# Order of the gate-score matmuls, and of the first hidden product, in a mixture-of-experts stage

**Profile.** How to read it: one execution, slowest core, us unless ns; L and a number is a source line. 1 busy time by engine, 2 the same in 40 slices (tenths; PEclk the granted TensorE clock), 3 DMA queues, 4 the chain that set the end, 5 groups by cost and what they waited for, 6 DMA issues and landing times. The chain is left out here.

```text
span 2634.2 us, 26813 instructions
## 1 busy us (share of the span) xinstructions
PE 2348.7 (89%) x9474; PEld 1014.0 (38%) x9474; DVE 1706.3 (65%) x1330; ACT 1057.0 (40%) x1203; POOL 1286.8 (49%) x546
## 2 busy tenths in 40 slices
PE   7987899878998789987768889999988899999998
PEld 3432343322433224332222245454431355555554
DVE  4799999999989999999995635554543411111111
ACT  3445554454544545445432434454432221111211
POOL 0689999999999999999982000000001200000000
PEclk9988999999999999999996699999995899999999
DMA  3211112211122111221112142322413021010110
GB/s 96 47 33 41 32 41 50 56 41 32 41 50 56 41 33 41 48 57 40 32 33 61 48 95 49 88 64 56 95 26 100 2 61 48 25 48 24 38 33 12
DMA packets 43314, 126.06 MB, mean 48 GB/s; under 512 B 11240, under 2 KB 12200, under 8 KB 42792
## 3 DMA queue, kind: packets, MB, share of 16 engines
q1 hardware_dynamic: 43176, 124.32, 19.1%
HBM read 32.99 MB, written 9.50 MB: 16 GB/s over the span
## 5 line engine op out<-in xcount | busy, mean ns | idle before, releaser
L704 POOL TENSOR_TENSOR hc<-hst,bc 128x1024 f32<-128x1024 f32 x384 | 908.6, 2386 | 114.4 <-DVE hst L641 108.4
L641 DVE TENSOR_TENSOR_SCAN hst<-pda,dbu 128x1024 f32<-128x1024 f32 x384 | 875.3, 2280 | 7.7 <-DVE dbu L632 7.5
L495 ACT ACTIVATE pda<-pda,a_neg 128x1024 f32<-128x1024 f32 x384 | 416.1, 1086 | 436.9 <-PE pda L328 433.7
L632 DVE TENSOR_TENSOR dbu<-pdtu,bc 128x1024 f32<-128x1024 f32 x384 | 461.8, 1203 | 57.7 <-PE pdtu L315 57.5
L328 PE MATMUL pda<-pdt,sel 128*128 128x512 f32 x768 | 290.1, 460 | 112.4 <-DVE hst L641 111.3
L315 PE MATMUL pdtu<-pdu,sel 128*128 128x512 f32 x768 | 312.3, 489 | 62.1 <-DVE dbu L632 60.0
L356 PE MATMUL py<-hc,ssum 128*32 128x256 f32 x3072 | 348.5, 526 | 17.2 <-POOL hc L704 16.6
L1672 DVE SCALAR_TENSOR_TENSOR termA<-pA,b,gA 128x1024 f32<-128x1024 f32 x16 | 20.6, 1285 | 462.7 <-PE pB L1537 462.7
L1579 ACT ACTIVATE hid<-ph,b 128x1024 f32<-128x1024 f32 x96 | 107.0, 1114 | 450.8 <-PE ph L1521 450.8
L328 PEld LDWEIGHTS pda<-pdt,sel 128*128 128x128 f32 x768 | 118.9, 195 | 369.6 <-DVE hst L641 273.2
L302 PE MATMUL pz<-xy,wbc 128*128 (+1 forms) x480 | 223.4, 553 | 6.1 <-issue 1.9
(11 more groups left out here) (209 smaller groups left out, 2575.7 us busy)
## 6 DMA issues: line engine op xcount, KB each, us to landing
pdt<-tH SPq DMA_DIRECT2D x48, 256.0 KB, 3.6
pdt<-tL SPq DMA_DIRECT2D x48, 256.0 KB, 4.3
pdu<-spW SPq DMA_DIRECT2D x48, 256.0 KB, 3.7
pdu<-spL SPq DMA_DIRECT2D x48, 256.0 KB, 4.3
stack<-hi SPq DMA_DIRECT2D x64, 128.0 KB, 2.4
stack<-lo SPq DMA_DIRECT2D x64, 128.0 KB, 2.4
gA<-gates_scratch SPq DMA_DIRECT2D x16, 512.0 KB, 4.4
udup<-xy SPq DMA_DIRECT2D x24, 256.0 KB, 4.6
```

Of the source, the lines that this page charges most:

```text
L495: nc.scalar.activation(pda[u % 2][:], pda[u % 2][:], ACT.Exp, scale=a_neg[:, g:g + 1]).then_inc(decay_done, 1)
L632: nc.vector.tensor_tensor(dbu[u % 3][:], pdtu[:], bc[:, k, 0, :], ALU.mult).then_inc(dbu_done, 1)
L641: nc.vector.tensor_tensor_scan(o(hst[u % NH_ST]), o(pda[u % 2]), o(dbu[u % 3]), 0.0, ALU.mult, ALU.add).then_inc(scan_done, 1)
L704: nc.gpsimd.tensor_tensor(hc[u % N_HC][:], hst[u % NH_ST][:], bc[:, k, 1, :], ALU.mult).then_inc(hc_done, 1)
```

**Starting point.**

| what | value |
|---|---|
| device time | 2626.6 us (median of 3) |
| profiled execution: its own time, its span | 2636.03 us, 2634.2 us |
| TensorE busy, share of the span | 2348.7 us, 89% |
| VectorE, ScalarE, GpSimd busy | 65%, 40%, 49% |
| TensorE idle ahead of the first W1 product | 6.4 us, ended by VectorE's L1609 |
| copy of the scores on VectorE (L1612) | 2074.99 us, takes 1.22 us |
| granted clock, 2009.0 to 2012.7 us | 0.50 |
| granted clock, 2033.0 to 2037.0 us | 1.00 |
| granted clock, 2053.8 to 2059.2 us (first W1 product) | 0.50 |
| granted clock, 2059.2 to 2060.3 us | 0.88 |
| granted clock, 2063.0 to 2075.0 us (rest of the scores) | 1.00 |

**Task.**

```python
scores = jnp.einsum('bsd,de->bse', x, gate_w) + gate_b
probs = jax.nn.softmax(scores, axis=-1)
topk_vals, topk_idx = jax.lax.top_k(probs, TOP_K)          # 2 of 4
mask = jnp.sum(jax.nn.one_hot(topk_idx, NUM_EXPERTS, dtype=probs.dtype), axis=-2)
masked = probs * mask
masked = masked / (jnp.sum(masked, axis=-1, keepdims=True) + 1e-09)
h = jax.nn.gelu(jnp.einsum('bsd,edh->ebsh', x, w1) + b1[:, None, None, :], approximate=False)
y = jnp.einsum('ebsh,ehd->ebsd', h, w2) + b2[:, None, None, :]
out = jnp.einsum('bse,ebsd->bsd', masked, y)
```

**Change tried.** The loop over the gate scores takes, for each set of four chunks, the operand tile outermost and the chunk inside it; before, it took both operands chunk by chunk. The first W1 product goes through the six parts with both halves of the tokens inside, and waits for xh, for xl and for the rest in xh[1] just before the parts that need them; before, all waits stood ahead of it.

```diff
-                for c in range(CH):
-                    s, g = divmod(c, CS)
+                for s in range(CH // CS):
                     for i in range(2):
-                        last = nc.tensor.matmul(psc[32 * g:32 * g + 32, s * HALF:(s + 1) * HALF], gw[i][:],
-                                                xy[i][:, c * HALF:(c + 1) * HALF], start=(i == 0), stop=(i == 1))
+                        for g in range(CS):
+                            c = s * CS + g
+                            last = nc.tensor.matmul(psc[32 * g:32 * g + 32, s * HALF:(s + 1) * HALF], gw[i][:],
+                                                    xy[i][:, c * HALF:(c + 1) * HALF], start=(i == 0), stop=(i == 1))
                 last.then_inc(s_sc, 1)
...
+            def first_hidden(b):
+
+                for i, (w, x) in enumerate(PARTS):
+                    if i == 0:
+                        pe.wait_ge(x_high, 2 * b + 1)
+                    elif i == 2:
+                        pe.wait_ge(x_low, b + 1)
+                    elif i == 4:
+                        pe.wait_ge(xB_low, b + 1)
+                    for half in range(2):
+                        last = nc.tensor.matmul(ph[:, half * HALF:(half + 1) * HALF], w[:, 0, 0:128].bitcast(F32R),
+                                                x[:, bass.ds(b * L + half * HALF, HALF)].bitcast(F32R),
+                                                start=(i == 0), stop=(i == len(PARTS) - 1))
+                last.then_inc(h_full, 1)
...
             def body(b, first):
-                pe.wait_ge(x_low, b + 1)
-                pe.wait_ge(xB_low, b + 1)
+                if not first:
+                    pe.wait_ge(x_low, b + 1)
+                    pe.wait_ge(xB_low, b + 1)
                 for n in range(NE):
-                    hidden(b, n)
+                    if first and n == 0:
+                        first_hidden(b)
+                    else:
+                        hidden(b, n)
                     if first and n == 0:
                         scores()
```

**After the run.** The edit hardly moved the run time (-0.48%).

The changed kernel takes 2616.39 us (median of 20 runs, 2599.61 to 2626.69), the kernel before, timed beside it, 2629.44 us (20 runs, 2614.65 to 2640.09): a ratio of 0.9952, 95% interval 0.9936 to 0.9967. By 2629.44 us that interval is 8.7 to 16.8 us.

The account below looks back on a forecast made before the run. TensorE was taken to bound the kernel to the end, with VectorE's copy setting when scores by token start, 13.0 us earlier. 2626.6 - 13.0 = 2613.6, with 0.2 for the clock: 2613.8 us, range 2611.8 to 2617.0.

Parts of the forecast that it names:

- variances of the normalisation: Earlier stage already in the new order, same shapes: half as many instructions take 2.06 us at full clock, 3.80 at half.
- The first product was to end 3 us earlier: First W1 product on TensorE: starts on xh at about 2050.2 us, ends near 2056.1 instead of 2059.2.
- VectorE was to set the start of the scores by token: Four subtractions hold VectorE until 2063.55, then its 1.2 us copy; scores by token start near 2064.9, not 2077.93.
- Everything behind moves with TensorE: Behind the start of scores by token: TensorE stays the bound to the end, so the 13.0 us carry through.
- 0.2 us for the clock: Allowance for the granted clock, set against the 13.0 us gain: 2613.6 becomes 2613.8 us.
- My milder case: Early, broken start holds the clock at half through the second product too, costing about 2 to 5 us of the gain.

**Why the prediction was right in its time, and where its steps failed.**

The prediction was 2613.8 us, a gain of 12.8 us; measured were 2616.39 us and a gain of 13.05 us by the medians of 20 runs each (8.7 to 16.8 us by the interval). The main cause is that the gate scores fell from 15.7 to 3.98 us of TensorE's time, because the matmuls no longer change between 128 and 64 rows (the channels that one matmul sums over) at every step. With that order alone the expert stage was 11.5 us shorter (573.6 against 585.1 us).

- The scores were forecast at 4.1 to 7.6 us, from variances of the normalisation, which have the same shapes and order. They took 3.98 us. At the full clock that they had, 4.1 us was the right size; the reason behind it was not right: I held four neighbouring groups in the order to be what lets them overlap. With the old order and 128 rows in every matmul the scores took 3.6 us, with one operand throughout or with two in turn. What costs is the change of row count: 15 changes before, 3 now. They were also forecast to run partly at half clock; the clock rose just before they began, and the second product ended 14.2 us into the stage, not at the forecast 15.4.
- The first product was to end 3 us earlier. It did, and alone this shortened the stage by 3.0 us (582.1 us).
- VectorE was to set the start of the scores by token, because its four subtractions hold up its copy, for a gain of 13.0 us up to there. It was 12.97 us. The Trainium skill's page "TensorEngine Tiling (Array Packing)", section PSUM Bottleneck, warns that behind a TensorE sped up by tiling the copy out of PSUM (the memory that TensorE writes its sums to) may become the bottleneck. The trace agrees in part: the copy does end TensorE's wait, but it takes only 1.23 us, and what makes it late is 12.54 us of subtractions ahead of it on VectorE.
- "Everything behind moves with TensorE", with 0.2 us for the clock, is the step that failed. By the forecast times TensorE would have waited about 0.4 us for that copy. It waited 1.64 us, as the scores and the second product were done sooner, then ran sixteen small matmuls, and in these the granted clock fell from 1.00 to 0.50 until the first W2 product was done. Scores by token, and that product, took 3.3 us longer than before (2.28 against 1.71 us, and 5.69 against 2.99 us). The gain in the stage was 9.7 us in the profiled execution, not 13.0. With the wait filled by seven spare matmuls the clock stayed at 1.00 and the stage took 572.4 us in place of 575.4.
- My milder case had the clock held low from the early start on, through the second product. It was full from the scores through the second product in every run with the early start; where it fell, it fell later, in or behind the small matmuls by token.

So the early start of the first product, worth 3.0 us alone, cost 1.8 us on top of the scores' order (575.4 against 573.6 us, one profiled execution of each): of the 3.0 us only 1.3 us reached the scores by token (15.89 against 17.22 us into the stage), the rest became TensorE's wait for VectorE, and the fall of the clock behind that wait took 3.3 us.

The absolute time came close partly by chance. The kernel before measured 2629.44 us beside the changed one, not 2626.6 us, and single executions of either spread over 25 us and more; in the eight profiles the expert stage began anywhere from 2027.1 to 2049.1 us, behind stages that are the same in all of them. The total of one execution can't separate 9.7 from 13.0 us; the length of the stage can. The medians can't either, as their interval holds both, so the measured gain of 13.05 us does not bear out the forecast of no loss behind the wait.

Open: whether the clock falls in every execution. It fell for some 7 us in all three profiles with the wait unfilled (1.64 to 2.05 us), and stayed full in the four profiles in which TensorE went from the second product to the small matmuls with hardly a pause: the kernel before, the scores' order alone, the early start alone, and the wait filled. But with VectorE's copy moved ahead of its last subtraction, and so no wait, it fell too, for some 3 us, and the product behind lost 1.65 us, though TensorE's sequence from the second product on was the one that kept the clock with the scores' order alone. A stretch of small matmuls and short waits was enough in that one profile; what decides it was not found out.

**What to carry to other kernels.**

Where matmuls of 32 columns are summed from operands of different row counts, go through all groups with one row count before the next; with 128 rows throughout, the order of groups and operands did not matter here (3.60 and 3.61 us for the scores in the old order). Before a shortened chain is credited in full, look for the engine that will end the wait in its place, and at the granted clock behind the new idle time: here the earlier start, worth 3.0 us alone, led to a wait and cost 1.8 us beside the new order. Where executions vary more than the effect, time the stage in the trace, from a fixed instruction to the end.

**What the runs showed of the hardware.**

TensorE started matmuls of different groups of 32 columns out of program order: in a program that alternated two 128-row operands, all eight records of one operand's four chunks started ahead of the first record of the other, and sixteen fp32 matmuls of 512 columns took 3.6 us, where they took 15.7 us when rows alternated between 128 and 64. Also, a pause of 0.38 us within the first W1 product did not delay the rise of the clock: it came at about 7 us into the stage with the early start, and at about 10 us with the later, unbroken one.
